# Inverse norms of queries and keys by one GpSimd power instruction per pair of chunks

### What does this kernel compute?

```python
def l2norm(t):
    return t / jnp.maximum(jnp.linalg.norm(t, axis=-1, keepdims=True), 1e-12)
...
    q = l2norm(q) * qs
    k = l2norm(k) * ksc
    q = q * cos * scale + rotate_half(q) * sin * scale
    inv = 1.0 / scale
    k = k * cos * inv + rotate_half(k) * sin * inv
    out = local_attention(q, k, v)
```

### What does the change do?

The logarithm and the exponential on ScalarE and the four small instructions of the Newton step on GpSimd are taken out for the queries and keys. In their place GpSimd raises the 16 floored sums of a pair to the power -0.5 with one instruction, in the even slot in which the sums are floored, after it has scaled that slot's chunk. The result is the inverse norm and no longer twice that, so the rotary tables, which are made on the host, lose their factor 0.5. The layer norm keeps its own logarithm and exponential.

```diff
-    for at_cos, at_sin, s in ((C_COS_Q, C_SIN_Q, 0.5 * QK_SCALE * scale), (C_COS_K, C_SIN_K, 0.5 / scale)):
+    for at_cos, at_sin, s in ((C_COS_Q, C_SIN_Q, QK_SCALE * scale), (C_COS_K, C_SIN_K, 1.0 / scale)):
...
-            pool.memset(threes[:, :], 3.0)
+            pool.memset(minus_half[:, :], -0.5)
...
-            def refine(step, pair, n):
-
-                done = 3 * pair + step
-                if step == 0:
-                    pool.wait_ge(seed_ready, pair + 1)
-                    pool.tensor_tensor(correction[:, n, :], seed[:, n, :], seed[:, n, :], ALU.mult
-                                       ).then_inc(correction_ready, 1)
...
-                if step == 3:
-                    pool.wait_ge(correction_ready, done)
-                    pool.tensor_tensor(twice_inv_norm[:, n, :], seed[:, n, :], correction[:, n, :], ALU.mult
-                                       ).then_inc(inv_norm_ready, 1)
...
-            def inverse_norms(it, nominal, u, s, step):
-
-                if in_body(nominal, u, s, SCALE):
-                    refine(step, 8 * it + 2 * u + (s - SCALE) // 2, (s - SCALE) // 2 % 2)
+            def inverse_norms(it, nominal, u, s):
+
+                if in_body(nominal, u, s, 2):
+                    pair, n = 8 * it + 2 * u + (s - 2) // 2, (s - 2) // 2 % 2
+                    pool.wait_ge(floored_ready, pair + 1)
+                    pool.tensor_tensor(inv_norm[:, n, :], norm2_floored[:, n, :], minus_half[:, :], ALU.pow
+                                       ).then_inc(inv_norm_ready, 1)
...
                 normed_probs(it, nominal, u, s, K)
                 normed_chunk(it, nominal, u, s, K)
+                inverse_norms(it, nominal, u, s)
 
             def odd_slot(it, nominal, u, s, K):
 
-                inverse_norms(it, nominal, u, s, 0)
                 normed_probs(it, nominal, u, s, K)
-                inverse_norms(it, nominal, u, s, 1)
...
-                inverse_norms(it, nominal, u, s, 2)
...
-                inverse_norms(it, nominal, u, s, 3)
                 normed_chunk(it, nominal, u, s, K)
...
                 values_out(it, nominal, u, s)
-                log_norms(it, nominal, u, s)
...
                 square_chunk(it, nominal, u, s, K)
-                seed_norms(it, nominal, u, s)
```

More of the change, by code:

```diff
@@ L57 @@
 MASKED = -float(2 ** 100)
-LOG_SCALE = 2.0 ** 16
-LOG_SHIFT = 8 * math.log(2.0)
-LOG_BIAS = 2.0 ** -100
 TABLES = "natural_log_exp_and_others"
@@ L130, in build @@
         ln_eps = sb("ln_eps", [P, 1])
-        log_shift = sb("log_shift", [P, 1])
-        log_bias = sb("log_bias", [P, 1])
-        threes = sb("threes", [P, 16])
+        minus_half = sb("minus_half", [P, 16])
         gates = sb("gates", [P, 2])
@@ L159, in build @@
         norm2_floored = sb("norm2_floored", [P, 2, 16])
[L160 to L163, removed]
+        inv_norm = sb("inv_norm", [P, 2, 16])
         shifted = sb("shifted", [P, TOKENS])
@@ L215, in build @@
             sem(n) for n in ("proj_ready", "v_ready", "qkT_ready", "s_ready", "pT_ready", "o_ready"))
-        squares_ready, norm2_ready, floored_ready, log_ready, seed_ready, correction_ready, inv_norm_ready = (
-            sem(n) for n in ("squares_ready", "norm2_ready", "floored_ready", "log_ready", "seed_ready",
-                             "correction_ready", "inv_norm_ready"))
+        squares_ready, norm2_ready, floored_ready, inv_norm_ready = (
+            sem(n) for n in ("squares_ready", "norm2_ready", "floored_ready", "inv_norm_ready"))
         sin_ready, cos_ready, summed_ready, rotated_ready = (
@@ L478, in _ @@
             pool.memset(norm2[:, :, :, 1], NORM_FLOOR ** 2)
-            pool.memset(log_shift[:, :], LOG_SHIFT)
-            pool.memset(log_bias[:, :], LOG_BIAS)
-            pool.memset(threes[:, :], 3.0)
+            pool.memset(minus_half[:, :], -0.5)
             pool.memset(mean_w[:, :], 1.0 / DIM)
@@ L530, in _ @@
             shift_low(0, 1)
-            def refine(step, pair, n):
-                done = 3 * pair + step
-                if step == 0:
-                    pool.wait_ge(seed_ready, pair + 1)
-                    pool.tensor_tensor(correction[:, n, :], seed[:, n, :], seed[:, n, :], ALU.mult
-                                       ).then_inc(correction_ready, 1)
-                if step == 1:
-                    pool.wait_ge(correction_ready, done)
[L541 to L546, removed]
-                if step == 3:
-                    pool.wait_ge(correction_ready, done)
-                    pool.tensor_tensor(twice_inv_norm[:, n, :], seed[:, n, :], correction[:, n, :], ALU.mult
-                                       ).then_inc(inv_norm_ready, 1)
             def normed_probs(it, nominal, u, s, K):
@@ L574, in normed_chunk @@
                                        rotated[:, cs, :].rearrange("p (h d) -> p h d", h=8),
-                                       twice_inv_norm[:, cs // 2, 8 * (cs % 2):8 * (cs % 2) + 8]
+                                       inv_norm[:, cs // 2, 8 * (cs % 2):8 * (cs % 2) + 8]
                                        .rearrange("p (h d) -> p h d", d=1).to_broadcast([P, 8, DHEAD]),
@@ L749, in values_out @@
                     act.copy(v_tokens[:, (u - ago) % 2, cols], ps[:, PS_V, :]).then_inc(v_kept, 1)
[L751 to L765, removed]
             def outputs_out(it, nominal, u, s):
```

### What did one profiled run look like?

One profiled execution on the slowest core, in us unless ns is written; L12 is line 12 of the kernel. 1 busy time (PEld: TensorE's weight loads), 2 busy tenths in 40 slices (PEclk: granted clock), 3 DMA queues, 4 the chain that ended last, 5 costly groups with the idle time before them and its releaser, 6 DMA issues.

```text
span 1857.0 us, 79494 instructions
## 1 busy us (share of the span) xinstructions
PE 1609.6 (87%) x30084; PEld 1124.7 (61%) x30084; DVE 1502.3 (81%) x3369; ACT 1431.6 (77%) x5312; POOL 933.0 (50%) x1837
## 2 busy tenths in 40 slices
PE   2489899899898898998998998998988989989976
PEld 2366666666566566666666666665666666666653
DVE  6698987988888778879879888888788798798763
ACT  3377978878878778779788788787787797797871
POOL 1176555456455455455554564554564554545530
PEclk9699999999999999999999999999999999999998
DMA  3022222222222222212222221222222222222210
GB/s 105 23 58 58 59 58 55 53 64 64 60 54 63 55 51 68 72 48 61 59 51 65 71 60 49 52 63 64 62 61 58 49 51 62 61 49 51 52 45 24
DMA packets 203419, 106.27 MB, mean 57 GB/s; under 512 B 33830, under 2 KB 200100, under 8 KB 203044
## 3 DMA queue, kind: packets, MB, share of 16 engines
q1 hardware_dynamic: 203044, 101.19, 21.7%
HBM read 18.38 MB, written 1.05 MB: 10 GB/s over the span
## 4 chain that ended last, share of the span: by engine, by line
PE 47%; ACT 28%; DVE 14%; issue 10%; SPq 1%; DMA 0%; ACTq 0%; DVEq 0%; POOL 0%
ACT exps L735 12%; PE ps L1312 11%; PE ps L1327 9%; PE ps L1190 6%; PE ps L1221 4%; PE ps L1350 4%; ACT attn_T L774 3%; PE ps L1373 3%; PE ps L1268 3%; PE ps L1181 3%; DVE neg_max L930 2%; ACT v_tokens L749 2%; PE ps L1255 2%; ACT gate_sb L708 2%; DVE rotated L991 2%
## 5 line engine op out<-in xcount | busy, mean ns | idle before, releaser
L735 ACT ACTIVATE exps<-ps,neg_max 128x64 f32<-128x64 f32 x1536 | 466.7, 329 | 168.2 <-DVE neg_max L930 167.7
L573 POOL TENSOR_TENSOR rotated<-rotated,twice_inv_norm 128x512 f32<-128x512 f32 x384 | 400.2, 1043 | 28.6 <-POOL twice_inv_norm L549 1.3
L537 POOL TENSOR_TENSOR correction<-seed 128x16 f32<-128x16 f32 x192 | 41.3, 215 | 622.6 <-ACT seed L764 622.6
L735 ACT ACTIVATION_READ_ACCUMULATOR exps<-ps,neg_max 128x1 f32 x1536 | 339.0, 221 | 0.0
L558 POOL TENSOR_TENSOR probs<-exps,inv_sum 128x256 f32<-128x256 f32 x384 | 236.0, 614 | 136.7 <-DVE inv_sum L936 135.2
L953 DVE TENSOR_TENSOR sin_part<-ps,rot 128x256 f32<-128x256 f32 x768 | 287.3, 416 | 15.6 <-ACT squares L783 15.6
L1312 PE MATMUL ps<-wqkv_high,shifted_low 128*128 128x512 f32 x576 | 269.8, 468 | 11.2 <-DVE rotated L991 6.5
L962 DVE TENSOR_REDUCE norm<-squares 128x8 f32<-128x512 f32 x384 | 260.6, 679 | 15.5 <-ACT squares L783 14.6
L982 DVE TENSOR_TENSOR ps<-ps,rot 128x512 f32<-128x512 f32 x384 | 266.8, 695 | 3.0 <-issue 0.7
L1221 PE MATMUL ps<-q_buf,v_moved 64*64 64x32 f32 x9216 | 216.6, 220 | 59.4 <-ACT exps L735 39.9
L991 DVE TENSOR_TENSOR rotated<-ps,sin_part 128x512 f32<-128x512 f32 x384 | 261.5, 681 | 3.6
(11 more groups left out here) (162 smaller groups left out, 3084.8 us busy)
## 6 DMA issues: line engine op xcount, KB each, us to landing
v_moved<-v_tokens SPq DMA_DIRECT2D x768, 64.0 KB
v_moved<-v_tokens SPq DMA_DIRECT2D x764, 32.0 KB, 2.4
wqkv_raw<-in_L_ffn_Wqkv_dram SPq DMA_DIRECT2D x48, 192.0 KB, 2.7
wo_sb<-in_L_ffn_Wo_dram SPq DMA_DIRECT2D x6, 512.0 KB, 5.5
shifted<-stream SPq DMA_DIRECT2D x24, 128.0 KB
shifted<-stream SPq DMA_DIRECT2D x24, 127.8 KB
w_sb<-in_L_ffn_W_dram SPq DMA_DIRECT2D x6, 341.0 KB
out_dram<-x_tok SPq DMA_DIRECT2D x4, 256.0 KB, 2.5
```

Source lines behind the costliest of these rows:

```text
L573: pool.tensor_tensor(rotated[:, cs, :].rearrange("p (h d) -> p h d", h=8), rotated[:, cs, :].rearrange("p (h d) -> p h d", h=8), twice_inv ...
L735: last = act.activation(exps[:, s % 2, j, :], ps[:, scores_bank(s), j * KT:(j + 1) * KT], ACT.Exp, bias=neg_max[:, s % 2, j:j + 1], accum_ ...
```

### How long did it take before?

| | before |
|---|---|
| median of 3 runs | 1857.65 us (1855.99 to 1859.38) |
| profiled execution, its own time | 1858.77 us |
| its span | 1857.0 us |
| TensorE busy | 1609.6 us, 87% |
| VectorE busy | 1502.3 us, 81% |
| ScalarE busy | 1431.6 us, 77% |
| GpSimd busy | 933.0 us, 50% |
| chain that ended last | PE 47%, ACT 28%, DVE 14%, issue 10% |

### Did it help?

Faster: a run takes 1.5% less time than it did.

The changed kernel takes 1829.01 us (1828.34 to 1831.04, four runs) beside 1856.9 us for the kernel before in the same comparison: the ratio is 0.985, with a 95% interval of 0.9833 to 0.9867. That is 27.9 us less. The profiled execution took 1831.04 us, with a span of 1829.3 us.

A forecast was written before the change was run, and what follows sets the result against it. No single engine was taken to bound the kernel: waits pass from TensorE to VectorE and, in some slots, through ScalarE. At most 38 us leaves the path, half counted, 19 us, with the power hidden: 1839 us, range 1823 to 1857 us.

The forecast's parts named there:

- How much is on the path: ScalarE's logarithm and exponential: on the chain in three of eight pairs, at most 0.53 us each, 38 us over 24 turns.
- the 128.7 us: ScalarE's busy time: two small instructions per pair, 338 and 332 ns long, lost over 192 pairs.
- The step that failed in size: ScalarE meets VectorE (81% busy) and TensorE (87% busy), little idle time close behind: half of 38 us counted, 19 us.
- The power on GpSimd: GpSimd waits 3.2 us per pair for the seed, so a power of up to about 3 us should be hidden.
- The way to the other side: GpSimd: a 6 us power makes 10 us per pair, sets the pace, ends near 2010 us; slower by over 0.2%: 0.14.

### Why the prediction came out right, and which term was too small

**The main cause of the gain.** The kernel became faster because ScalarE no longer runs a logarithm and an exponential per pair of chunks. With these two put back into the changed kernel, into tiles that nobody reads, it took 1860.3 us, the time of the kernel before (1858.7 us in those runs). With these two alone left out of the kernel before, GpSimd's four small instructions kept, it took 1829.2 us, the time of the changed kernel (1829.0 us). By these medians nothing else in the change makes a difference of more than 2 or 3 us.

**How much is on the path.** The prediction read from the chain of waits that about three pairs of eight had the two instructions on the path, up to 0.53 us each time, and so at most 38 us. The count was good: over the whole chain of before the logarithm stands in 76 of 192 pairs, 70 of them the first, third or sixth pair of a turn. The amount per pair was somewhat high. Logarithm and exponential are 15.7 and 19.1 us of the chain, 34.8 us, 0.46 us per pair. What a pair with both on the path can lose is less again, 0.39 us by the timeline of ScalarE at one such place: the instructions are 0.34 and 0.33 us long, but the next one starts some 0.2 us after the start of each. For the same reason ScalarE's busy time fell by 65.7 us, and not by the 128.7 us that the prediction got by adding up the two lengths. The Trainium skill, page "ScalarE: Activation LUTs", section "What ACT_TABLE_LOAD costs", gives about 280 ns plus 0.833 ns per element for an activation with a bias tile, an estimate of 293 ns for 16 elements. The trace has 338 and 332 ns (means) for these two, and there the measurement decides.

**The step that failed in size.** The prediction then halved the sum, to 19 us, since VectorE and TensorE "have little idle time close behind". That step was wrong. A turn has eight pairs, and VectorE floors the sums once for each. At the first, third and sixth pair the time from one flooring by VectorE to the next became 0.38, 0.26 and 0.39 us shorter (means over 20 turns), 1.03 us of 3 times 0.39 us: nearly nine tenths of what the path held was kept, and not half. The second and the fourth pair, which were hardly ever on the chain, gained 0.14 and 0.09 us; why they did was not traced. That makes 1.26 us per turn, about 30 us in 24 turns, where the kernel without the two instructions was 29.5 us faster. The plain product, 76 pairs times 0.39 us, gives 29.6 us, but so close a match is luck: a loss at the third pair and a gain at two others cancel in it. The forecast of 1839 us was 10 us too high because of the halving; the 0.53 us in place of 0.39 us kept it from being further off.

**The power on GpSimd.** The prediction said that a power of up to about 3 us hides in the time in which GpSimd waited for the seed, 3.2 us per pair. It takes 2.90 us, close to that limit. No row of the kernel before showed this duration, so that it came out below the limit was luck. With a multiplication of 0.22 us in its place the kernel took 1827.0 us, so 2 us of the power come out by the medians, and the interval overlaps that of the changed kernel. In the profiled executions, one of each, the power costs 3 us in the first turn (50.8 us against 47.8 us) and nothing in the later ones (medians of 70.71 and 70.69 us).

**The way to the other side.** The prediction held that a power of 6 us lets GpSimd set the pace of the kernel, near 10 us per pair and 2010 us in all. With two powers in a row, 5.8 us per pair, a pair took 9.7 us and the kernel 2027.5 us in the one run, with GpSimd at 81% of the chain. The mechanism is real and its price was well worked out; what kept the change on the good side is that the power takes half of that. Where between 2.9 and 5.8 us it stops being hidden, no run shows.

### What carries over to other kernels?

Count how often an instruction stands on the chain of waits, and multiply by the time until the next instruction of its engine can start, not by its length. Don't halve this for busy neighbours without a row that shows the next path within that distance: here the places on the chain kept nearly nine tenths. An operation may be moved to an engine on which it takes far longer, if it fits there into a wait that the move itself removes: here 557 us of GpSimd replaced some 298 us of ScalarE and GpSimd instructions (their lengths added up), and the kernel became 1.5% faster. Before that, work out the whole load of the receiving engine per period, as the margin can be narrow: a second power of the same size made the kernel 2027.5 us.

### What did the runs show of the hardware?

A power on GpSimd cost 13 times a multiplication of the same size: 2902 ns against 221 ns for 128x16 numbers in f32, and a product of 128x512 took 1046 ns. The Trainium skill, page "GPSIMD Engine Reference", section "Elementwise — side-by-side cycle accounting", gives 4497 ns for an addition of two tiles with 2048 elements per partition, an estimate of 2.2 ns per element. The large product in this trace comes near that, with 2.04 ns per element. The two small instructions lie far above it, with 14 and 181 ns per element for the multiplication and the power, and for them the measurement decides.

A small instruction of ScalarE held its engine for less than its length: the logarithm and the exponential were 338 and 332 ns long, and in the stretch of the timeline read here the next instruction started 0.21 and 0.19 us after the start of each.
